# A second tile for the spread gates, new orders of the instructions, and separate orders for the first steps and for the end

## The chip, the cores and the metric

The kernel runs on one core of one Trainium2 chip. The core has a matrix engine (TensorE, PE in the profile), a vector engine (VectorE, DVE), an activation engine (ScalarE, ACT), a general engine (GpSimd, POOL) and a queue that issues transfers (SyncE, SP). The metric is the device time of one execution in microseconds (us); of several runs the median is taken.

## The reference

Everything is float32. `x` holds 16 images of 64 channels and 56 by 56 pixels. For every pixel the reference computes a gated 3x3 unfold, linear attention with a class token for each image, and a mixture of six experts of which the best two count.

```python
def _L0_tok_ref(x, W1, b1, W2, b2, W3, b3):
    t = _unfold3x3(x)                                       # [b, 3136, 576]
    h1 = relu(einsum('bld,dc->blc', t, W1) + b1)
    s = sigmoid(einsum('blc,cd->bld', h1, W2) + b2)
    return einsum('bld,dc->blc', t * s, W3) + b3

def linear_attention(x, w_qkv, w_out, b_out):
    q, k, v = split(x @ w_qkv)                              # 8 heads of 8
    q = elu(q) + 1; k = elu(k) + 1
    kv = einsum('bnhd,bnhm->bhdm', k, v)                    # over the whole image
    z = 1 / (einsum('bnhd,bhd->bnh', q, k.sum(axis=1)) + EPS_ATTN)
    return einsum('bnhd,bhdm,bnh->bnhm', q, kv, z).reshape(B, N, D) @ w_out + b_out
def _L0_attn_ref(x, ...):
    h = x + linear_attention(rmsnorm(x, w_norm1), ...)
    return h + rmsnorm(h, w_norm2)

def _L0_ffn_ref(features, ...):
    rh = relu(features @ router_w1 + router_b1)
    top_w, top_i = top_k(softmax(rh @ router_w2 + router_b2), 2)
    routing_weights = softmax(top_w)
    h1 = relu(einsum('bsd,edh->bseh', features, expert_w1) + expert_b1)
    h2 = relu(einsum('bseh,ehf->bsef', h1, expert_w2) + expert_b2)
    expert_out = einsum('bsef,efo->bseo', h2, expert_w3) + expert_b3
    return sum(take_along_axis(expert_out, top_i) * routing_weights)

h = _L0_tok_ref(x, ...)
h = concatenate([cls_tok, h], axis=1)                       # 3137 tokens
h = h + _L0_attn_ref(_layernorm(h), ...)
h = h + _L0_ffn_ref(_layernorm(h), ...)
```

## The kernel before

Two images are worked on together, one on the lower and one on the upper 64 partitions. Eight rows of pixels of such a pair are a block: 448 pixels, 56 blocks, and a 57th block that holds only the 8 columns of the class tokens. Since attention needs the sums over a whole image (7 blocks), the work of a block comes in two halves, some eight steps apart.

The first half of block s: `w1` and `hidden` (first layer of the gate), `w2` with `gate_tanh` and `gate_pixels` (nine units: matmul on PE, tanh on ACT, product on DVE), `w3` with `unfold_out`. One step later, for r = s, the normalisation and the keys: `center_a`, `square_a`, `var_mean_a`, `spread_u`, `q_prod`, `kv_prod`, `spread_hn`, `kv_outer`, `sum_kv`.

The second half, for block t or f: `attention`, `att_channels`, `out_proj`, `residual`; a norm that goes over PE, DVE, POOL and back (`mean_sq_b`, `rms_b_`, `spread_b`, `rms_normed`, `block_out`); a second one (`center_b`, `var_mean_b`, `variance_b`, `rstd_b_`, `spread_c`, `normed_b`) that gives the tile y. Then the experts: `router`, `router_relu` and `logits`; 21 small DVE instructions that choose the two experts (`gates_part` 0 to 10); `gates_channels` (PE) and `gates_copy` (ACT) turn the gates; SP saves them to device memory (`save_gates`) and reads them back, spread over 64 partitions each, into the tile `gate_sp` (`spread_gates`); `expert_h1` with `relu1`, `expert_h2` with `relu2`, `gate_hidden` (product with `gate_sp` on DVE), `expert_bias` and `expert_out`, `result` (DVE), `out_tokens`, `out_copy`, `store_out`.

All eight PSUM banks are shared. What matters here: all of the second half up to y goes over the one bank F6. `router`, `logits`, `gates_channels`, `expert_bias` and `expert_out` share the bank M0. `w1`/`w3` and `expert_h1` share L0, `w2` and `expert_h2` share S0 and S1. A matmul that takes a bank over waits for the reader of what was in it, and these waits are written out by hand.

Every engine executes its instructions in the order in which they are written, and there is no scheduler: one loop over 76 steps writes the order of each engine as a list of calls with guards. So the first ten steps have only first halves, and the last eleven only second halves, in the order that was made for a step with both. In the middle, SP issues in each step `save_gates`, `store_out`, `spread_gates` and, last, `load_x` for the step after next.

## Time and profile before

| | us |
|---|---|
| median of 3 runs | 2071.0 (2063.97 to 2075.6) |
| the profiled execution | 2064.24, of which its span is 2062.5 |
| PE busy | 1929.0 (94%) |
| DVE, ACT, POOL busy | 1295.1, 1086.0, 499.9 |
| first steps, 0 to 245.4 | 245.4, PE busy 207.2 |
| middle, 45 steps with both halves, 245.4 to 1767.9 | 1522.5, PE busy 1498.9 |
| end, from the 46th `result` to the 57th | 291.3, PE busy 222.5 |

The stages are read from the view of busy time by stretch. The end begins where the last block's first half is about to run out, at the `result` of block 46. PE's busy time also holds time at a lower clock: the granted clock is 1.00 (2.4 GHz) in the middle and 0.79 to 0.87 on the mean in the end.

### The profile page before, as it was taken

The numbers are of one execution on the slowest core, as the hardware profiler recorded it, in microseconds if no ns is written. First come the engines' busy times: TensorE is split into PE (matmuls) and PEld (weight loads), VectorE is DVE, ScalarE is ACT, GpSimd is POOL, SyncE is SP. The second block draws the span as 40 slices with busy tenths as digits, with TensorE's granted clock in tenths as the row PEclk, the third lists the DMA queues.
The fourth block names the chain that finished last, engine by engine and source line by source line (L and its number), as shares of the span: only waits on it lengthen the run. The fifth ranks groups of instructions, "written<-read, shape, count | busy, mean of one in ns | idle before, by whom it ended". The sixth has DMA issues, their size and how long they took to land.

```text
span 2062.5 us, 38206 instructions
## 1 busy us (share of the span) xinstructions
PE 1929.0 (94%) x13033; PEld 809.1 (39%) x13033; DVE 1295.1 (63%) x3687; ACT 1086.0 (53%) x2213; POOL 499.9 (24%) x346
## 2 busy tenths in 40 slices
PE   7888999999999999999999999999999999977775
PEld 2333344434444443444444444444444434333332
DVE  3455667576767676766667666767576767654553
ACT  3443555555555555555565655555555555543333
POOL 0112222222222222222222222222222222222120
PEclk9999999999999999999999999999999999978887
DMA  3121242424242423333333424242424232223222
GB/s 114 69 77 51 54 110 59 115 58 115 58 115 65 108 84 89 89 85 95 78 101 72 108 65 112 61 115 58 115 60 114 74 99 73 49 64 64 59 50 61
DMA packets 77184, 168.31 MB, mean 82 GB/s; under 512 B 6048, under 2 KB 62272, under 8 KB 76992
## 3 DMA queue, kind: packets, MB, share of 16 engines
q1 hardware_dynamic: 76992, 165.87, 31.0%
q8 instruction: 105, 1.72, 0.4%
q14 instruction: 87, 0.71, 0.1%
HBM read 151.80 MB, written 14.05 MB: 80 GB/s over the span
## 4 chain that ended last, share of the span: by engine, by line
issue 70%; POOL 19%; PE 8%; ACT 1%; DMA 1%; DVE 1%; POOLq 0%; SPq 0%; ACTq 0%; DVEq 0%
POOL rstd_b L877 4%; POOL rms_b L877 4%; POOL rstd_h L877 4%; POOL sum_b L899 3%; POOL h L915 3%; PE ps L352 2%; PE ps L324 2%; PE ps L368 1%; PE ps L386 0%; ACT th L701 0%; DMA gate_sp<-gates_d 0%; PE ps L371 0%; PE ps L400 0%; PE ps L443 0%; PE ps L631 0%
## 5 line engine op out<-in xcount | busy, mean ns | idle before, releaser
L701 ACT ACTIVATE th<-ps,b_half 128x448 f32<-128x448 f32 x504 | 300.5, 635 | 294.8 <-PE ps L352 247.3
L941 DVE SCALAR_TENSOR_TENSOR gated<-th,x_tile 128x448 f32<-128x448 f32 x504 | 307.6, 621 | 63.8 <-ACT th L701 37.7
L352 PE MATMUL ps<-h,packed 64*128 64x448 f32 x896 | 226.9, 582 | 30.9 <-ACT f L830 16.3
L1270 DVE TENSOR_TENSOR gh<-f,gate_sp 128x448 f32<-128x448 f32 (+1 forms) x342 | 190.6, 612 | 101.1 <-DMA gate_sp<-gates_d 88.5
L820 ACT ACTIVATE f<-ps,packed 128x448 f32<-128x448 f32 (+1 forms) x342 | 196.4, 627 | 107.5 <-PE ps L594 107.5
L830 ACT ACTIVATE f<-ps,packed 128x448 f32<-128x448 f32 (+1 forms) x342 | 201.6, 634 | 84.0 <-DVE gh L1270 82.8
L368 PE MATMUL ps<-gated,w_half 128*64 128x448 f32 x896 | 207.0, 562 | 0.0
L877 POOL TENSOR_TENSOR rstd_u<-var_u,exponent 112x8 f32<-112x8 f32 (+1 forms) x57 | 92.3, 1619 | 468.9 <-DVE var_u L967 468.9
L324 PE MATMUL ps<-x_tile,packed 128*64 128x448 f32 x896 | 185.2, 555 | 8.6 <-DMA x_tile<-x_rows 7.0
L594 PE MATMUL ps<-y,packed 64*128 64x448 f32 (+1 forms) x684 | 182.1, 610 | 2.9 <-ACT f L820 2.4
L946 DVE TENSOR_REDUCE sums_c<-ps 112x8 f32<-112x512 f32 (+1 forms) x57 | 39.0, 684 | 225.6 <-PE ps L379 225.6
L614 PE MATMUL ps<-f,packed 64*64 64x448 f32 (+1 forms) x1368 | 164.7, 551 | 9.4 <-ACT f L830 9.3
L631 PE MATMUL ps<-gh,packed 128*64 128x448 f32 (+1 forms) x684 | 163.9, 591 | 6.8 <-DVE gh L1270 6.5
L877 POOL TENSOR_TENSOR rms_b<-ms_b,exponent 112x8 f32<-112x8 f32 (+1 forms) x57 | 92.9, 1630 | 297.2 <-DVE ms_b L1123 297.2
L877 POOL TENSOR_TENSOR rstd_b<-var_b,exponent 112x8 f32<-112x8 f32 (+1 forms) x57 | 92.9, 1630 | 258.8 <-DVE var_b L1150 258.8
L899 POOL TENSOR_TENSOR sum_b<-ring,h 128x448 f32<-128x448 f32 x56 | 67.6, 1208 | 361.3 <-DVE h L1113 361.3
L718 ACT ACTIVATE xc_a<-ps 128x448 f32<-128x448 f32 (+1 forms) x57 | 30.6, 537 | 208.7 <-PE ps L400 208.7
L352 PEld LDWEIGHTS ps<-h,packed 64*128 64x128 f32 x896 | 69.8, 187 | 147.7 <-ACT th L701 58.2
L324 PEld LDWEIGHTS ps<-x_tile,packed 128*64 128x64 f32 x896 | 61.8, 139 | 98.0 <-issue 97.8
L915 POOL TENSOR_TENSOR h<-nrm_b,sum_b 128x448 f32<-128x448 f32 (+1 forms) x57 | 63.5, 1114 | 143.3 <-DVE nrm_b L1140 143.3
L877 POOL TENSOR_TENSOR rstd_h<-var_h,exponent 112x8 f32<-112x8 f32 (+1 forms) x57 | 92.3, 1619 | 0.0
L368 PEld LDWEIGHTS ps<-gated,w_half 128*64 128x64 f32 x896 | 49.5, 136 | 104.5 <-issue 62.4
(140 smaller groups left out, 3036.5 us busy)
## 6 DMA issues: line engine op xcount, KB each, us to landing
gate_sp<-gates_d SPq DMA_DIRECT2D x112, 672.0 KB, 7.6
x_tile<-x_rows SPq DMA_DIRECT2D x56, 696.0 KB, 5.4
x_tile<-x_rows SPq DMA_DIRECT2D x56, 580.0 KB, 3.9
out<-out_t SPq DMA_DIRECT2D x56, 224.0 KB, 5.2
gates_d<-gates_c SPq DMA_DIRECT2D x56, 21.0 KB
packed<-pack SPq DMA_DIRECT2D x1, 682.0 KB, 9.3
packed<-pack SPq DMA_DIRECT2D x1, 448.0 KB, 5.9
packed<-pack SPq DMA_DIRECT2D x1, 366.0 KB, 3.0
```

What stands on the lines that cost most here:

```text
L324: pe.matmul(as_rows(bank(L0, p0=64 * img, p1=64 * img + 64)), cst("w1", m * C, (m + 1) * C), x_view(s, 2 * m + img), start=(m == 0), stop= ...
L352: pe.matmul(bank(S0 + img), cst("w2", m * P, (m + 1) * P)[half(img)], h1[half(img), :], start=True, stop=True).then_inc(s_done, 1)
L368: pe.matmul(bank(L0, p0=64 * img, p1=64 * img + 64), w3_half[:, m * C:(m + 1) * C], gated[u % 4][:, :], start=(m == 0), stop=False).then_i ...
L594: pe.matmul(bank(L0 + img, n), cst("ew1", ep * P, (ep + 1) * P)[half(img)], y[f % 2][half(img), 0:n], start=True, stop=True).then_inc(fh1_ ...
L614: pe.matmul(ps[col, S0 + img, 0:n], cst("ew2", ep * C, (ep + 1) * C)[half(top)], f1[(2 * ep + img) % 4][half(top), 0:n], start=True, stop= ...
L631: pe.matmul(bank(M0, n, 64 * img, 64 * img + 64), cst("ew3", j * C, (j + 1) * C), gh[j % 4][:, 0:n], start=False, stop=(ep == 2)).then_inc ...
L701: act.activation(th[(u + s) % 4][:, :], bank(S0 + u % 2), ACT.Tanh, bias=b2_half[:, m:m + 1], scale=0.5).then_inc(th_set, 1)
L820: act.activation(f1[j % 4][:, 0:n], bank(L0 + j % 2, n), ACT.Relu, bias=cst("eb1")[:, j // 2:j // 2 + 1]).then_inc(f1_set, 1)
L830: act.activation(f2[j % 4][:, 0:n], bank(S0 + j % 2, n), ACT.Relu, bias=cst("eb2")[:, j:j + 1]).then_inc(f2_set, 1)
L877: return pool.tensor_tensor(dst[0:tw, 0:n], src[0:tw, 0:n], exponent[0:tw, 0:n], ALU.pow)
L941: dve.scalar_tensor_tensor(as_rows(gated[u % 4][:, :]), as_rows(th[(u + s) % 4][:, :]), 1.0, x_view(s, u), ALU.add, ALU.mult).then_inc(gat ...
L1270: dve.tensor_tensor(gh[j % 4][:, 0:n], f2[j % 4][:, 0:n], gate_sp[:, j % 2 * (E // 2) + j // 2, 0:n], ALU.mult).then_inc(gh_set, 1)
```

## The change

It does five things.

1. `gate_sp` becomes two tiles, used in turn. `spread_gates(f)` then waits only until the products of block f-2 have been made.
2. The loops over steps are replaced by written lists for the first steps, a loop over the steps with both halves (from step 11 or 12 to 55 or 56), and written lists for the end, on every engine. In the middle most neighbours stay; `att_channels` and `out_proj` move behind `kv_prod`, `w3(step,0)` and `w3(step,1)` stand together, `expert_bias` moves ahead of `w1`, and ACT's last two `relu2` move from the next step to the end of their own.
3. With the order, the waits that guard the banks are rewritten, many of them for single blocks of the end.
4. In the end (f from 50 on) `router(f)` waits only until the gates of block f-1 have been copied, no longer for `result(f-1)`; `gates_channels(f)` waits for `result(f-1)` instead, and `expert_bias(f)` until the logits of f+1 have been read. On F6, `att_channels`, `out_proj` and `mean_sq_b` of the next block go between the two norms of the present one.
5. The guards of the expert tiles (four f1, f2 and gh each) ask for exactly the last use of the tile (`earlier`).

The core of the diff:

```diff
-        gate_sp = sb("gate_sp", [P, E, N])
+        gate_sp = [sb(f"gate_sp{k}", [P, E, N]) for k in range(2)]
...
+        def earlier(k, j):
+            return k - (1 if j < 2 else 5 if j < 4 else 3)
...
-                if E * (f - 1) > 0:
-                    sp.wait_ge(gh_set, E * (f - 1))
+                if E * (f - 2) > 0:
+                    sp.wait_ge(gh_set, E * (f - 2))
...
-            for step in STEPS:
-                if 1 <= step - 10 <= CLS_T: save_gates(step - 10)
-                if 1 <= step - 12 <= CLS_T: store_out(step - 12)
-                if 1 <= step - 10 <= CLS_T: spread_gates(step - 10)
-                if 3 <= step + 2 <= BLOCKS: load_x(step + 2)
...
+            for step in range(11, 57):
+                if step - 11 >= 1: store_out(step - 11)
+                spread_gates(step - 10); save_gates(step - 9)
+                if step + 2 <= 56: load_x(step + 2)
...
             def att_channels(t):
                 pe.wait_ge(att_set, 2 * t)
-                if 1 <= t - 1:
+                if t == 1:
+                    pass
+                elif t == 49 or t == 51 or t == 53:
+                    pe.wait_ge(sumc_done, t - 1)
+                elif t == 52:
+                    pe.wait_ge(sumb_done, t - 1)
+                elif t >= 54:
+                    pe.wait_ge(nrm_set, t - 1)
+                else:
                     pe.wait_ge(y_set, t - 1)
...
             def router(f):
-                if 1 <= f - 1:
+                if f == 1:
+                    pass
+                elif f >= 50:
+                    pe.wait_ge(gatesc_set, f - 1)
+                else:
                     pe.wait_ge(res_set, f - 1)
...
             def gates_channels(f):
                 pe.wait_ge(gate_step, GATE_STEPS * f)
+                if f >= 50:
+                    pe.wait_ge(res_set, f - 1)
...
             def expert_bias(f):
                 pe.wait_ge(gatesc_set, f)
+                if 49 <= f <= 56:
+                    pe.wait_ge(gate_step, GATE_STEPS * (f + 1 - 1) + 1)
...
             def relu2(f, j):
-                if k - 2 - j % 2 > 0:
-                    act.wait_ge(gh_set, k - 2 - j % 2)
+                if earlier(k, j) > 0:
+                    act.wait_ge(gh_set, earlier(k, j))
```

Where the order moves, by the place that matters.

PE in the end, before: one whole block. `y` in the first row is `router`'s, `att` is `att_channels`, `rh` `logits`, `att_c` `out_proj`, `sq_b` `mean_sq_b`, `g_all` `gates_channels`, `res0` `out_tokens`.

```order
L545 MATMUL ps<-y1,packed 32x224 x4
L386 MATMUL ps<-packed,att 128x112 x4
L559 MATMUL ps<-packed,rh 112x12 x4
L508 MATMUL ps<-att_c,packed 64x448 x2
L379 MATMUL ps<-packed,sq_b 112x128 x4
L570 MATMUL ps<-packed,g_all 12x112 x4
L647 MATMUL ps<-packed,res0 112x128 x4
L594 MATMUL ps<-y1,packed 128x448 x2
L482 MATMUL ps<-kv_m1,ring1 112x72 x8
L386 MATMUL ps<-packed,rx_b 128x112 x4
```

The same engine in the end, after, from `gates_channels(f)` on; `y0` in the third row is already the router of block f+1, `h3_2` is `center_b`, `sq_c` `var_mean_b`, `gates_c` `expert_bias(f)`.

```order
L642 MATMUL ps<-packed,g_all 12x112 x4
L735 MATMUL ps<-packed,res0 112x128 x4
L612 MATMUL ps<-y0,packed 32x224 x4
L398 MATMUL ps<-packed,rx_b 128x112 x4
L674 MATMUL ps<-y1,packed 128x448 x2
L629 MATMUL ps<-packed,rh 112x12 x4
L398 MATMUL ps<-packed,att 128x112 x4
L674 MATMUL ps<-y1,packed 128x448 x2
L580 MATMUL ps<-h3_2,packed 64x448 x2
L517 MATMUL ps<-kv_m1,ring5 112x72 x8
L391 MATMUL ps<-packed,sq_c 112x128 x4
L704 MATMUL ps<-gates_c,packed 128x448
```

The router and the logits moved from the head of the chain of their own block to behind the gates of the block before, and the two norms of neighbouring blocks now stand between one another.

SP in the middle, before: one step, `save_gates` to `load_x`.

```order
L263 DMA gates_d0<-gates_c 12x448
L287 DMA out<-out_t0 112x2x256
L274 DMA gate_sp<-gates_d0 64x6x448 x2
L255 DMA x_tile0<-x_rows 128x1160
L255 DMA x_tile0<-x_rows 128x1392
```

SP in the middle, after.

```order
L264 DMA gates_d0<-gates_c 12x448
L256 DMA x_tile1<-x_rows 128x1160
L256 DMA x_tile1<-x_rows 128x1392
L288 DMA out<-out_t1 112x2x256
L275 DMA gate_sp0<-gates_d0 64x6x448 x2
```

The load of x moved between the saving and the spreading of the same gates; before, the load of the step stood just ahead of the save.

## Rows read from the trace of the kernel before

**Rows 1.** The page, slices of the span: PE's busy tenths and its granted clock.

```profile
PE   7888999999999999999999999999999999977775
...
PEclk9999999999999999999999999999999999978887
```

**Rows 2.** Busy time by stretch (start:end, length, busy and count by engine, clock, DMA).

```profile
75.90:155.90 80.00, 70.01 (x448) 27.04 (x448) 41.17 (x88) 35.67 (x73) 12.94 (x8) 1.00 0.19 66
155.90:245.40 89.50, 78.03 (x514) 32.80 (x514) 48.85 (x129) 38.00 (x79) 20.98 (x14) 0.92 0.21 60
379.60:1730.50 1350.90, 1330.14 (x9252) 560.47 (x9252) 907.96 (x2597) 768.83 (x1561) 355.14 (x240) 1.00 0.34 88
...
1767.90:1859.10 91.20, 77.57 (x494) 33.80 (x494) 53.99 (x163) 40.68 (x83) 22.12 (x16) 0.87 0.25 55
1859.10:1995.90 136.80, 104.55 (x590) 45.06 (x590) 70.99 (x211) 53.20 (x105) 27.77 (x20) 0.81 0.29 60
1995.90:2059.20 63.30, 40.39 (x249) 18.07 (x249) 26.84 (x103) 23.50 (x58) 7.33 (x8) 0.79 0.27 60
```

**Rows 3.** The same view for `hidden` (L693, once a step) alone.

```profile
379.60:1730.50 1350.90, 25.07 (x40) 1.00 0.34 88
```

**Rows 4.** Waits of PE, 379.6 to 1730.5, then 75.9 to 155.9 (total, times, longest).

```profile
PE ps L352 <- ACT f L830: 14.1, 32, 0.9
...
PE ps L352 <- ACT th L701: 5.0, 4, 1.2
PE ps L379 <- ACT sq_a L726: 4.4, 4, 1.1
```

**Rows 5.** Timeline of one middle step (start, length, what; idle before and its end).

```profile
918.36 2.23 DVE L1270 TENSOR_TENSOR gh<-f,gate_sp 128x448 f32<-128x448 f32 x4 [1.97 <-DMA gate_sp<-gates_d]
...
919.94 0.97 PE L631 MATMUL ps<-gh,packed 128*64 128x448 f32 x4
921.44 1.02 PE L352 MATMUL ps<-h,packed 64*128 64x448 f32 x4 [0.53 <-ACT f L830]
```

**Rows 6.** Timeline of SP in the same step: start and length of each issue.

```profile
902.89 0.84 SPq L255 DMA_DIRECT2D x_tile<-x_rows  x2
903.82 0.34 SPq L263 DMA_DIRECT2D gates_d<-gates_c  x1
...
908.87 1.42 SPq L274 DMA_DIRECT2D gate_sp<-gates_d  x2
```

**Rows 7.** Timeline of one block in the end, from one `result` to the next.

```profile
1913.90 0.62 DVE L1279 TENSOR_TENSOR res<-h,ps 128x448 f32<-128x448 f32 x1 [0.57 <-PE ps L631]
1914.67 0.58 PE L545 MATMUL ps<-y,packed 64*32 64x224 f32 x8 [0.84 <-DVE res L1279]
...
1919.91 1.10 PE L379 MATMUL ps<-packed,sq_b 128*112 128x128 f32 x4 [2.52 <-ACT sq_b L764]
...
1922.19 0.91 PE L570 MATMUL ps<-packed,g_all 112*12 112x112 f32 x4 [1.17 <-DVE g_all L1260]
...
1923.69 0.31 SPq L263 DMA_DIRECT2D gates_d<-gates_c  x1
...
1925.23 1.36 SPq L274 DMA_DIRECT2D gate_sp<-gates_d  x2
...
1941.23 0.62 DVE L1279 TENSOR_TENSOR res<-h,ps 128x448 f32<-128x448 f32 x1 [0.57 <-PE ps L631]
```

**Rows 8.** Busy time by stretch inside that block, where the clock is low.

```profile
1909.50:1912.90 3.40, 3.15 (x10) 0.76 (x10) 2.52 (x6) 1.16 (x2) 0.00 (x0) 0.51 0.00 0
...
1919.60:1926.40 6.80, 5.32 (x26) 3.55 (x28) 3.49 (x12) 2.22 (x6) 2.50 (x2) 0.50 0.14 38
```

**Rows 9.** The page, DMA issues: size and us from issue to landing.

```profile
gate_sp<-gates_d SPq DMA_DIRECT2D x112, 672.0 KB, 7.6
```

**Rows 10.** Groups by line, 1859.1 to 1995.9 (busy, mean ns | idle before).

```profile
L1270 DVE TENSOR_TENSOR gh<-f,gate_sp 128x448 f32<-128x448 f32 x30 | 16.9, 620 | 4.4 <-PE ps L631 4.4
L877 POOL TENSOR_TENSOR rms_b<-ms_b,exponent 112x8 f32<-112x8 f32 x5 | 8.2, 1647 | 12.8 <-DVE ms_b L1123 12.8
```

More of the change, by code:

```diff
@@ L27 @@
 CLS_T = BLOCKS + 1
-LAST_STEP = 76
 SLOTS = 10
@@ new lines, in _ @@
+            w2(9, 0); var_mean_a(8); att_channels(1); w2(9, 1); out_proj(1); w3(9, 0); w2(9, 2); w3(9, 1)
+            spread_u(8); mean_sq_b(1); w2(9, 3); kv_prod(8); q_prod(8); w2(9, 4); w3(9, 2); spread_b(1); w3(9, 3)
+            w3(9, 4); center_b(1); spread_hn(8); var_mean_b(1); w1(10, 0); w1(10, 1); w1(10, 2); kv_outer(8)
+            w1(10, 3); w1(10, 4); center_a(9); attention(2); w2(10, 0); spread_c(1); var_mean_a(9); router(1)
+            att_channels(2); logits(1); w2(10, 1); out_proj(2); w3(10, 0); w2(10, 2); w3(10, 1); spread_u(9)
@@ new lines, in _ @@
+            mean_sq_b(2); w2(10, 3); kv_prod(9); q_prod(9); w2(10, 4); w3(10, 2); spread_b(2); w3(10, 3); w3(10, 4)
+            expert_h1(1, 0); gates_channels(1); center_b(2); expert_h1(1, 1); expert_h2(1, 0); expert_h1(1, 2)
+            spread_hn(9); var_mean_b(2); w1(11, 0); w1(11, 1); expert_h2(1, 1); w1(11, 2); kv_outer(9); w1(11, 3)
+            w1(11, 4); center_a(10); attention(3); expert_bias(1); expert_h2(1, 2); expert_out(1, 0); spread_c(2)
+            var_mean_a(10); w2(11, 0); expert_out(1, 1); expert_out(1, 2); w2(11, 1); router(2); spread_u(10)
@@ new lines, in _ @@
+            center_a(56); expert_h2(47, 2); att_channels(49); expert_out(47, 0); spread_c(48); expert_out(47, 1)
+            expert_out(47, 2); out_proj(49); out_tokens(47); router(48); var_mean_a(56); logits(48); mean_sq_b(49)
+            expert_h1(48, 0); spread_u(56); expert_h2(48, 0); q_prod(56); kv_prod(56); spread_b(49)
+            gates_channels(48); center_b(49); spread_hn(56); expert_bias(48); var_mean_b(49); kv_outer(56)
+            expert_h1(48, 1); attention(50); spread_c(49); expert_h1(48, 2); expert_h2(48, 1); attention(51)
@@ new lines, in _ @@
+            att_channels(50); expert_h2(48, 2); out_proj(50); expert_h1(49, 0); expert_out(48, 0); mean_sq_b(50)
+            expert_out(48, 1); expert_out(48, 2); expert_h2(49, 0); out_tokens(48); router(49); spread_b(50)
+            logits(49); expert_h1(49, 1); attention(52); center_b(50); expert_h1(49, 2); var_mean_b(50)
+            expert_h2(49, 1); att_channels(51); out_proj(51); gates_channels(49); spread_c(50); expert_h2(49, 2)
+            mean_sq_b(51); router(50); expert_h1(50, 0); logits(50); att_channels(52); attention(53)
@@ new lines, in _ @@
+            expert_bias(49); spread_b(51); expert_h1(50, 1); out_proj(52); expert_h1(50, 2); center_b(51)
+            var_mean_b(51); expert_out(49, 0); expert_out(49, 1); mean_sq_b(52); expert_out(49, 2); spread_c(51)
+            gates_channels(50); out_tokens(49); router(51); spread_b(52); logits(51); expert_h2(50, 0); center_b(52)
+            attention(54); var_mean_b(52); expert_bias(50); expert_h1(51, 0); expert_h2(50, 1); att_channels(53)
+            out_proj(53); expert_h2(50, 2); spread_c(52); expert_out(50, 0); expert_out(50, 1); mean_sq_b(53)
@@ new lines, in _ @@
+            expert_out(50, 2); expert_h2(51, 0); gates_channels(51); out_tokens(50); router(52); spread_b(53)
+            expert_h1(51, 1); logits(52); att_channels(54); expert_h1(51, 2); center_b(53); attention(55)
+            var_mean_b(53); expert_bias(51); out_proj(54); expert_h2(51, 1); expert_h1(52, 0); spread_c(53)
+            expert_h2(51, 2); expert_out(51, 0); expert_out(51, 1); mean_sq_b(54); expert_out(51, 2)
+            expert_h2(52, 0); gates_channels(52); out_tokens(51); router(53); spread_b(54); expert_h1(52, 1)
@@ new lines, in _ @@
+            logits(53); att_channels(55); expert_h1(52, 2); center_b(54); attention(56); var_mean_b(54)
+            expert_bias(52); out_proj(55); expert_h2(52, 1); expert_h1(53, 0); spread_c(54); expert_h2(52, 2)
+            expert_out(52, 0); expert_out(52, 1); mean_sq_b(55); expert_out(52, 2); expert_h2(53, 0)
+            gates_channels(53); out_tokens(52); router(54); spread_b(55); expert_h1(53, 1); logits(54)
+            att_channels(56); expert_h1(53, 2); center_b(55); expert_bias(53); var_mean_b(55); expert_h1(54, 0)
@@ new lines, in _ @@
+            center_b(57); out_tokens(54); var_mean_b(57); router(56); logits(56); expert_h1(55, 1); expert_bias(55)
+            spread_c(57); expert_h1(55, 2); expert_h2(55, 0); expert_h2(55, 1); expert_h1(56, 0); expert_h2(55, 2)
+            expert_out(55, 0); expert_out(55, 1); expert_out(55, 2); expert_h2(56, 0); gates_channels(56)
+            out_tokens(55); router(57); expert_h1(56, 1); expert_h1(56, 2); logits(57); expert_h2(56, 1)
+            expert_bias(56); expert_h2(56, 2); expert_h1(57, 0); expert_h1(57, 1); expert_h1(57, 2)
@@ L687, in _ @@
+            expert_out(56, 0); expert_out(56, 1); expert_out(56, 2); expert_h2(57, 0); gates_channels(57)
+            out_tokens(56); expert_bias(57); expert_h2(57, 1); expert_h2(57, 2); expert_out(57, 0)
+            expert_out(57, 1); expert_out(57, 2); out_tokens(57)
         @block.scalar
```

527 lines of the change are left out of this document (371 added, 156 removed).

## The prediction

> **What bounds the kernel now.** I read the busy time by stretch first, since the share of the page is a mean over stages with different limits. It shows three of them [rows 1, 2].
>
> In the middle PE is the bound: 40 steps take 1350.9 us, 33.77 us each, with PE busy for 33.25 us of it at full clock [rows 2, 3]. Only 0.52 us a step are idle. The waits of PE name one place: the second layer of the gate (`w2(step,0)`, L352) waits for `relu2` on ACT (L830), 14.1 us over the 40 steps, 0.35 us each [rows 4]. Behind `relu2` stand the products `gate_hidden`, which waited for the transfer of the gates until 918.36; PE's wait follows at 921.44 [rows 5].
>
> In the first steps a step takes 20.0 us (80.0 us for four), PE busy 17.5 us, and the waits are those of one chain through ACT: 5.0 and 4.4 us in four steps [rows 2, 4].
>
> In the end, 291.3 us from the 46th `result` to the 57th, PE is busy for 77.57 + 104.55 + 40.39 = 222.5 us, at a granted clock of 0.79 to 0.87 on the mean [rows 2]. There the order in which a block's work is written is the bound. From one `result` to the next pass 1941.23 - 1913.90 = 27.3 us, and PE waits for DVE's `result`, for the square that follows the residual (2.52 us) and for the last of the gates (1.17 us) [rows 7]. Nothing of the neighbouring blocks stands between them on PE.
>
> **The end, part by part.** What PE must do there: a clock of 0.87, 0.81 and 0.79 on the mean means that 26%, 38% and 42% of the three stretches ran at the lower level (1.2 GHz), 24 + 52 + 27 = 102 us. In two such stretches PE was busy for 3.15 of 3.40 and 5.32 of 6.80 us, 83% [rows 8]. So some 85 us of the 222.5 are worth half at full clock, and the work is about 222.5 - 42 = 180 us. For one full block: 104.55 / 5 = 20.9 us busy, of which 8.5 us at the lower level, leaves 16.7 us.
>
> The change sets the next block's router, logits and norms between the stations of a block. Three limits are left for a full block.
>
> First, PE: 16.7 us.
>
> Second, the chain over bank M0, which still closes through the new wait of `gates_channels` for `result`: from `gates_channels` at 1922.19 to the issue of the spreading at 1925.23 are 3.0 us, then 7.6 us to landing, six products of 16.9 / 30 = 0.56 us (3.4), the last pair of `expert_out` with its hop about 1 us, `result` 0.62 us: 15.6 us [rows 7, 9, 10]. Router, logits and the choice of the experts (1914.67 to 1922.19 with their waits, 7.5 us) leave it, and that is the core of the gain.
>
> Third, DVE, which is in order and is given all of block f+1's choice of experts ahead of block f's products. It is busy for 70.99 / 5 = 14.2 us a block [rows 2]; it must wait for the router and the logits of f+1 (about 3.5 us behind `gates_channels`), and for the attention two places on. Walking through the written order with the durations of this block, the first product comes some 13 us behind `gates_channels`, and six products, one normalisation, one sum and `result` (3.4 + 0.6 + 0.8 + 0.6) close the round at 18.5 us.
>
> I take DVE's 18.5 us for blocks 50 to 55, now five at 27.3 and one at 25.8. The chain over F6, with the two POOL powers of 1.65 us [rows 10], comes to about 16 and is covered. Blocks 47 to 49 still wait for the `result` before them and carry the rest of the first half; walking through them I get 30, 28 and 27 us, 85 instead of 91.2. Block 56 has no neighbour to cover the transfer: 17 us. Block 57 is the class tokens' alone, as now 12.5 us. Sum: 85 + 6 x 18.5 + 17 + 12.5 = 225.5; now 291.3. I take off 63 us rather than 66, for hops that I did not see.
>
> The bounds: PE's 180 us and an uncovered last block of 12.5 leave 99 us at the most. At the least, blocks 50 to 55 stay at 24 us by waits that I overlook: 33 us less gain, some 30 us.
>
> **The clock in the end.** In the first steps PE idles 2.5 us in 20, in pieces of up to 1.2 us, and the granted clock is 1.00 all the same [rows 2, 4]. At 16.7 of 18.5 us the end would be busier than that, with shorter pieces, so I count PE at full clock. The Trainium skill speaks against it (TensorE: Matmul & The Clock Gate, section A second HAM failure mode: psum-queue depth-cycling): a kernel that goes through PSUM banks in turn idles briefly and often between groups, and its clock goes to and fro. By that rule the interleaved end would keep its low stretches; the first of the rivals gives its time.
>
> **The middle, part by part.** The amount of PE work is the same, and counting the written row I find 18 changes between matmuls over 64 and over 128 rows before and after, so PE's time by itself does not move. What moves is waiting. The wait of 0.35 us goes: `w2(step,0)` now stands behind `relu2` of the step before. Against it I see three short new ones from the written order and the durations of rows 5: `w2(step,2)` follows the logits at once and must wait for two tanh with a relu between them (about 0.35 us); `var_mean_a` waits for a square that now stands behind two `relu2` (0.2); `center_b` waits for POOL somewhat longer (0.2). Some of them will swallow each other. I take 0.2 us a step less, 45 x 0.2 = 9 us; the bounds are all idle time gone (45 x 0.52 = 23 us less) and the new ones on top of the old (45 x 0.3 = 14 us more).
>
> The second `gate_sp` is worth nothing by itself: in the middle the spreading waits today for the landing of the save, not for the products, and in the end `gates_channels(f)` waits for `result(f-1)`, behind which all products of f-1 lie. What counts in the middle is the queue. The save was issued 0.93 us behind the load of x and took 908.87 - 903.82 = 5.05 us; in the end, without that load, 1925.23 - 1923.69 = 1.54 us [rows 6, 7]. After the change the save goes first and the load stands between save and spreading. The three transfers stay the same in sum, so the gates land about as long behind `gates_channels` as now, 1 us sooner at best. Their users on DVE are the products and, now behind three of them, `spread_c`; by my walk they have 0.3 us to spare.
>
> **The first steps.** `hidden` goes ahead of the copy and the square on ACT, which takes away the wait of 1.1 us a step [rows 4]; but PE then waits for `hidden` itself (0.9), the product ahead of `w3(s,0)`, which now comes before `w2(s,2)` (1.1), and the next `w1` waits for `unfold_out` (0.3). I get 19.5 instead of 20.0 us, 8 steps, 4 us; steps 9 to 11 with PE idle for 89.5 - 78.0 = 11.5 us and a clock of 0.92 [rows 2] I give 1 us. Bounds: 8 x 2.5 us = 20 us less, and nothing.
>
> **The sum** against the profiled execution: 2064.24 - 63 - 9 - 5 = 1987 us. The median of the runs shown stands 7 us above that execution, which is near the lowest of the three; I add 3 us for it, 1990 us.
>
> **The rivals.** First, the clock stays low in the end. For it speaks that each low stretch now follows waits of 1 to 2.5 us [rows 7, 8]; against it the first steps. With the same share of low time (10.2 of 27.3 us, 37%) in a round of 18.5 us, PE loses 18.5 x 0.37 x 0.83 / 2 = 2.8 us, over 9 rounds about 25: 2015 us. Chance 0.13.
>
> Second, the change does not do what it says in the end: DVE, in order, waits in block f+1's choice of experts while block f's products stand ready behind it, and the round stays at 24 us. For it speaks that DVE waits today at each station; against it that the stations now have other work between them. 1990 + 6 x 5.5 = 2023 us. Chance 0.12.
>
> Third, slower: the gates arrive late in every middle step because the spreading now queues behind the load of x, and `expert_out` and `spread_c` on PE both wait for DVE. The price is the load's share of the queue, up to the 3.5 us between 5.05 and 1.54 [rows 6, 7], times 45: 158 us, 2148 us. It decides from 1.5 us a step on (68 us of gain elsewhere over 45 steps). Against it speaks that the load went ahead of save and spreading all along. Chance 0.04.
>
> **How the numbers follow.** The forecast has the remaining 0.71. Its own range, by the bounds of the three terms, of which not all meet, is 1945 to 2010. The range of 8 in 10 reaches up over the first two rivals: 1945 to 2030. About 0.5% is what a measurement of this kernel can tell from no change, 10 us; faster by more than that are the forecast and nearly all of the first two rivals, 0.94; within it 0.03; slower 0.03.
>
> **What would show it.** In the changed profile the `result`s of blocks 50 to 55 should follow each other in 18 to 20 us (now 27.3), with a clock above 0.95 from there to block 55; the waits of PE for the square of the residual should be gone. In the middle a step should take 33.3 to 33.8 us, with PE's wait for `relu2` gone and small ones for tanh ahead of `w2(step,2)`. In the first steps 19 to 20 us. I am wrong if a middle step moves by more than 0.5 us either way, which 45 steps turn into over 20 us, or if the end's round stays above 22 us.

## The result, and the profile after

The changed kernel takes 1933.5 us (median of 4 runs, 1930.0 to 1935.2); the kernel before takes 2067.5 us (4 runs, 2060.0 to 2075.6). The ratio is 0.936, 95% interval 0.933 to 0.938: 134 us less. Foreseen were 1990 us and 1945 to 2030, so the sign was right and the time lies 11.5 us below the range.

Where the time went is read from the `result`s on VectorE, which cut the span into the three stages of the prediction (profiled executions, 2064.2 and 1934.8 us):

| stage | before | after | difference | foreseen |
|---|---|---|---|---|
| to the first `result` | 249.4 | 229.9 | -19.5 | -5 |
| `result` 1 to 46 (45 middle steps) | 1518.5 | 1465.9 | -52.6 | -9 |
| `result` 46 to 57 (the end) | 291.2 | 234.0 | -57.2 | -63 |

The end, the main term, came within 6 us of its forecast. The middle gave six times the term it had, and the first steps four times.

The page of the kernel after, which answers to [rows 1]: only the last two of the 40 slices have a mean granted clock below 0.9.

```profile
PE   7899999999999999999999999999999999998886
...
PEclk9999999999999999999999999999999999999987
```

Busy time by stretch of the kernel after, which answers to [rows 2] (start:end, length, then busy time and count of PE, PEld, DVE, ACT, POOL, then the granted clock): four first steps, the others, the middle, and the end in three pieces.

```profile
70.60:146.70 76.10, 68.12 (x448) 26.86 (x448) 40.72 (x88) 35.79 (x72) 12.95 (x8) 1.00 0.20 70
146.70:229.90 83.20, 74.31 (x528) 31.06 (x528) 54.41 (x136) 41.48 (x83) 23.16 (x15) 1.00 0.22 65
229.90:1695.80 1465.90, 1450.88 (x10400) 624.17 (x10402) 1020.30 (x2917) 868.65 (x1755) 400.75 (x272) 1.00 0.35 91
1695.80:1785.00 89.20, 79.37 (x590) 35.94 (x589) 66.33 (x205) 46.45 (x96) 31.07 (x21) 0.98 0.25 56
1785.00:1882.90 97.90, 84.21 (x546) 35.02 (x548) 65.95 (x204) 49.01 (x100) 28.38 (x21) 0.93 0.38 84
1882.90:1929.70 46.80, 34.37 (x199) 12.82 (x199) 16.96 (x67) 20.08 (x50) 0.89 (x2) 0.75 0.35 76
```

The third line holds the surprise. Over 45 steps PE is busy for 1450.88 / 45 = 32.24 us a step. Before it was 33.25 us [rows 2]. The idle time went from 0.52 to 0.33 us. So 1.0 of the 1.2 us by which a middle step became shorter are PE's own working time, which the prediction had held to be the same.

The timeline shows where. In the kernel before, `out_proj` (L508) and `w2(step,4)` (L356), both products of 64 by 64, stand five microseconds apart, and each holds PE from its start to the next start: 929.58 - 928.78 = 0.80 us and 934.80 - 933.90 = 0.90 us (start, length, what; kernel before, PE).

```profile
928.78 0.97 PE L508 MATMUL ps<-att_c,packed 64*64 64x448 f32 x4
929.58 0.92 PE L416 MATMUL ps<-u_a,wq_n 64*64 64x448 f32 x4
930.43 1.13 PE L443 MATMUL ps<-wkv_n,u_a 64*112 64x128 f32 x16
...
933.90 0.97 PE L356 MATMUL ps<-h,packed 64*64 64x448 f32 x4
934.80 0.60 PE L368 MATMUL ps<-gated,w_half 128*64 128x448 f32 x2
```

In the kernel after they are written one behind the other (L553 and L368), and their instructions overlap: from 924.38 to 925.31 are 0.93 us for both (kernel after, PE).

```profile
923.66 0.97 PE L432 MATMUL ps<-u_a,wq_n 64*64 64x448 f32 x4
924.38 0.59 PE L368 MATMUL ps<-h,packed 64*64 64x448 f32 x2
924.46 0.54 PE L553 MATMUL ps<-att_c,packed 64*64 64x448 f32 x2
924.80 0.54 PE L368 MATMUL ps<-h,packed 64*64 64x448 f32 x2
924.84 0.54 PE L553 MATMUL ps<-att_c,packed 64*64 64x448 f32 x2
925.31 1.72 PE L380 MATMUL ps<-gated,w_half 128*64 128x448 f32 x8
926.97 0.55 PE L642 MATMUL ps<-packed,g_all 112*12 112x112 f32 x4
```

`out_proj` reads rows of one half and writes the same half; `w2(step,4)` reads one half and writes the other. Between them they use all four quadrants of the array. The Trainium skill (TensorEngine Tiling (Array Packing), section Tiling Modes) has four independent tiles of 64 by 64, and the trace agrees: 0.93 us for two products that cost 1.70 us apart. Standing side by side is not enough for it: in the kernel before, `out_proj` is followed at once by `q_prod` (L416), which also writes the half that it reads, and the two cost 0.80 + 0.85 us, one after the other. The overlap could have been read before the change: in the kernel before, `center_a` (L400) and `w1(step,4)` (L328) stood side by side, from 916.36 to 917.16, 0.80 us for both (kernel before, PE).

```profile
916.36 0.59 PE L400 MATMUL ps<-ring,packed 64*64 64x448 f32 x2
916.37 0.59 PE L328 MATMUL ps<-x_tile,packed 64*64 64x448 f32 x2
916.78 0.54 PE L400 MATMUL ps<-ring,packed 64*64 64x448 f32 x2
916.80 0.54 PE L328 MATMUL ps<-x_tile,packed 64*64 64x448 f32 x2
917.16 0.56 PE L614 MATMUL ps<-f,packed 64*64 64x448 f32 x4
```

### The profile page after: what moved, and what is told of

Same layout as the page of the kernel before. It is cut to its first block, busy times and chain, and to the rows that moved or that the text cites. A ratio compares the mean times of both kernels' runs of the same rounds, so it can differ in the third digit from the quotient of the medians.

```text
span 1933.0 us, 38307 instructions
## 1 busy us (share of the span) xinstructions
PE 1847.3 (96%) x13033; PEld 786.1 (41%) x13033; DVE 1293.6 (67%) x3687; ACT 1088.2 (56%) x2213; POOL 505.3 (26%) x346
## 4 chain that ended last, share of the span: by engine, by line
issue 70%; POOL 20%; PE 5%; DVE 2%; DMA 2%; ACT 1%; POOLq 0%; SPq 0%; DVEq 0%; ACTq 0%
POOL rstd_h L1072 4%; POOL rms_b L1072 4%; POOL rstd_b L1072 4%; POOL sum_b L1094 3%; POOL h L1110 3%; PE ps L713 1%; DMA gate_sp<-gates_d 1%; POOL rstd_u L1072 1%; PE ps L674 1%; PE ps L694 1%; DVE gh L1469 1%; PE ps L398 0%; PE ps L334 0%; DMA x_tile<-x_rows 0%; DMA gates_d<-gates_c 0%
## 5 line engine op out<-in xcount | busy, mean ns | idle before, releaser
L1141 DVE SCALAR_TENSOR_TENSOR gated<-th,x_tile 128x448 f32<-128x448 f32 x504 | 312.1, 622 | 29.5 <-ACT th L840 14.5
L1469 DVE TENSOR_TENSOR gh<-f,gate_sp 128x448 f32<-128x448 f32 (+1 forms) x342 | 194.6, 615 | 128.0 <-DMA gate_sp<-gates_d 102.2
L364 PE MATMUL ps<-h,packed 64*128 64x448 f32 x896 | 229.0, 588 | 13.1 <-ACT th L840 6.2
L380 PE MATMUL ps<-gated,w_half 128*64 128x448 f32 x896 | 195.7, 553 | 1.2 <-DVE gated L1141 1.2
L674 PE MATMUL ps<-y,packed 64*128 64x448 f32 (+1 forms) x684 | 174.7, 588 | 6.8 <-ACT f L959 4.9
L694 PE MATMUL ps<-f,packed 64*64 64x448 f32 (+1 forms) x1368 | 173.5, 572 | 5.1 <-ACT f L969 3.5
L713 PE MATMUL ps<-gh,packed 128*64 128x448 f32 (+1 forms) x684 | 157.5, 567 | 7.6 <-DVE gh L1469 6.9
L694 PEld LDWEIGHTS ps<-f,packed 64*64 64x64 f32 x1368 | 37.3, 134 | 116.1 <-issue 112.0
```

Of the source, the lines that this page charges most:

```text
L364: pe.matmul(bank(S0 + img), cst("w2", m * P, (m + 1) * P)[half(img)], h1[half(img), :], start=True, stop=True).then_inc(s_done, 1)
L380: pe.matmul(bank(L0, p0=64 * img, p1=64 * img + 64), w3_half[:, m * C:(m + 1) * C], gated[u % 4][:, :], start=(m == 0), stop=False).then_i ...
L674: pe.matmul(bank(L0 + img, n), cst("ew1", ep * P, (ep + 1) * P)[half(img)], y[f % 2][half(img), 0:n], start=True, stop=True).then_inc(fh1_ ...
L694: pe.matmul(ps[col, S0 + img, 0:n], cst("ew2", ep * C, (ep + 1) * C)[half(top)], f1[(2 * ep + img) % 4][half(top), 0:n], start=True, stop= ...
L713: pe.matmul(bank(M0, n, 64 * img, 64 * img + 64), cst("ew3", j * C, (j + 1) * C), gh[j % 4][:, 0:n], start=False, stop=(ep == 2)).then_inc ...
L1141: dve.scalar_tensor_tensor(as_rows(gated[u % 4][:, :]), as_rows(th[(u + s) % 4][:, :]), 1.0, x_view(s, u), ALU.add, ALU.mult).then_inc(gat ...
```

## The experiments

Two questions: does the pair make the middle's gain, or the waits that went; and what made the first steps shorter. All times are medians; results 1 to 46 and the first `result` are read from each run's own trace. In the last columns, PE's busy time in the window 400 to 1600 us is scaled to one mean middle step (share of the 1200 us times the step), and the rest of the step is idle. The runs on the first steps (e2, e4, e12) and on the gate tile (e7) are told below.

| run | time | first `result` | `result` 1 to 46 | mean step | PE busy | PE idle |
|---|---|---|---|---|---|---|
| before | 2067.5 | 249.4 | 1518.5 | 33.74 | 33.20 | 0.54 |
| after | 1933.5 | 229.9 | 1465.9 | 32.57 | 32.23 | 0.34 |
| e1, pair split | 1982.0 | 230.4 | 1513.2 | 33.63 | 33.28 | 0.35 |
| e3, `relu2` late | 1968.4 | 230.1 | 1505.1 | 33.45 | 32.27 | 1.18 |
| e5, attention later | 1924.1 | 230.6 | 1455.9 | 32.35 | 32.06 | 0.29 |
| e6, two pairs | 1977.1 | 231.5 | 1503.9 | 33.42 | 31.90 | 1.52 |
| e10, two pairs, again | 1962.7 | 231.4 | 1491.3 | 33.14 | 32.22 | 0.92 |
| e8, load ahead | 1993.0 | 231.0 | 1513.4 | 33.63 | 32.30 | 1.33 |
| e9, before + pair | 2072.8 | 250.6 | 1525.1 | 33.89 | 32.93 | 0.96 |
| e11, before + pair, again | 2074.9 | 250.2 | 1526.0 | 33.91 | 32.56 | 1.35 |
| e13, before + save ahead | 2044.9 | 246.2 | 1503.0 | 33.40 | 33.17 | 0.23 |
| e14, before + both | 2070.0 | 245.9 | 1524.7 | 33.88 | 32.57 | 1.31 |
| e15, the middle alone | 2041.3 | 253.8 | 1474.1 | 32.76 | 32.23 | 0.53 |

**The pair split (e1).** One product of 128 rows goes between the two.

```diff
-  q_prod(step - 1); out_proj(step - 8); w2(step, 4); w3(step, 2); w3(step, 3)
+  q_prod(step - 1); out_proj(step - 8); w3(step, 2); w2(step, 4); w3(step, 3)
```

> The changed kernel with one product of the gates, w3(step, 2), put between out_proj and w2(step, 4) in the middle steps, so that these two 64x64 products no longer stand side by side; nothing else is moved. Theory of the pair: the two work in opposite quadrants of the array and run together (0.94 us for both, 1.70 us apart), so the middle step goes from 32.27 to 33.0-33.2 us, 45 steps cost 34 to 41 us, and the time is about 1968 to 1975 us. Rival, the waits that went away made the middle step shorter: at most 0.2 us per step come back, 1933 to 1942 us.

1982.0 us, ratio to before 0.959 (0.956 to 0.962): 48 us of the 134 are gone again, 47.3 of them in the middle, and PE's busy time is back at 33.28 us while its idle time did not move. The two products take 0.85 and 0.90 us again (timeline of e1, PE).

```profile
944.88 0.97 PE L432 MATMUL ps<-u_a,wq_n 64*64 64x448 f32 x4
945.68 0.92 PE L553 MATMUL ps<-att_c,packed 64*64 64x448 f32 x4
946.53 0.97 PE L380 MATMUL ps<-gated,w_half 128*64 128x448 f32 x4
947.44 0.97 PE L368 MATMUL ps<-h,packed 64*64 64x448 f32 x4
948.34 0.97 PE L380 MATMUL ps<-gated,w_half 128*64 128x448 f32 x4
949.24 0.55 PE L642 MATMUL ps<-packed,g_all 112*12 112x112 f32 x4
```

That is 0.82 us more; the step grew by 1.05. The rest lies beside it, from start to next start in the two timelines: the two `w3` products that were cut apart take 0.91 + 0.90 = 1.81 us instead of 1.66, and `q_prod` ahead of the pair takes 0.80 instead of 0.72. Together that is 1.05 us. The theory of the pair stands, and it was undersized by what lies beside the pair.

**The pair in the first steps (e2), `hidden` (e4), both (e12).**

```diff
-  kv_prod(0); q_prod(0); w2(1, 4)        # e2, e12: in steps 1 to 10
+  q_prod(0); kv_prod(0); w2(1, 4)
-  hidden(1); center_a(0); square_a(0)    # e4, e12: in steps 1 to 10
+  center_a(0); square_a(0); hidden(1)
```

> The changed kernel with q_prod and kv_prod exchanged in the first ten steps, so that q_prod no longer stands beside w2(s, 4); the middle and the end are as changed. Theory of the pair: about 0.4 us per step come back, the first result moves from 229.9 to 233-235 us and the time to about 1937. Rival, a first step is a chain through TensorE, ScalarE and VectorE in which TensorE's time is hidden (it idles 2 of 19 us): the first result stays at 229-231 us.

> The changed kernel with hidden behind center_a and square_a on ScalarE in the first ten steps, as before the change. Theory: a first step's chain begins with hidden, so 0.8 to 1.0 us per step come back, the first result moves from 229.9 to 238-240 us, the time to about 1942-1944. Rival, the first steps became shorter through TensorE's pair and the clock: the first result stays at 229-232 us and the time at 1932-1937.

> The changed kernel with both things undone in the first ten steps: q_prod and kv_prod exchanged (no pair), and hidden behind center_a and square_a. If the two add up, the first result is at 229.9 + 4.7 + 10.3 = 245 us and the time about 1948; if they hide one another, at 240-242 us; if they explain all of the first steps, with the stretches of half clock that the kernel before has there, at 249 us.

1938.2, 1946.1 and 1948.6 us. The first `result` came at 234.6 us without the pair (+4.7), at 240.2 us with `hidden` behind (+10.3), and at 243.0 us with both (+13.1). Each is real. They seem to hide one another by 2 us, but e4 alone of the three has a stretch at the lower clock there (75.8 to 82.6 us, granted clock 0.50), and by the starts of `hidden` that step took 22.5 us where its neighbours took 20.0. From start to start a step at full clock takes 19.0 us after, 19.7 in e2, 20.0 in e4 and 20.6 in e12: 0.7, 1.0 and 1.6 us more, so the two add up. PE's waits show it for `hidden`: three waits of 1.7 us lie in this window of e4, where the kernel after has four of 0.75 us (e4, 75.9 to 155.9; engine, line, releaser: total, times, longest).

```profile
PE ps L364 <- ACT h L832: 5.1, 3, 1.7
```

6.4 us of the 19.5 are not explained by these two. In the first steps of the kernel before the granted clock was at the lower level (1.2 GHz) in three stretches of 6.8 us, from 35.5, 158.4 and 202.8 us on; after the change and in e12 in none. The first of them lies in a step of 23.0 us among steps of 20.0, the second in one of 25.0 us, which at full clock, in e9, takes 22.1. At 3 us for each of the three, an estimate from these steps, they are worth some 9 us. The other moves of the first lists go both ways: at full clock a step of the kernel before takes 20.0 us against 20.6 in e12, while the steps 8 and 9, where the second halves set in, took 56.4 us before and 45.2 in e12. No run takes the clock and these moves apart.

**The late `relu2` (e3).**

```diff
-  center_a(step - 1); square_a(step - 1); hidden(step); ...; relu2(step - 9, 4); relu2(step - 9, 5)
+  center_a(step - 1); square_a(step - 1); relu2(step - 10, 4); hidden(step); relu2(step - 10, 5); ...
```

> The changed kernel with relu2(f, 4) and relu2(f, 5) back at their old places in the middle steps, around hidden of the next step. Theory: w2(step, 0) waits for relu2(f, 5) again, 0.35 to 0.45 us per step, 16 to 20 us in 45 steps, about 1950 to 1954 us. Rival: the wait only moves to another place in the step as it does now with hidden first, and the time stays at 1931 to 1938 us.

1968.4 us, 35 more than after, twice what was expected: the wait of `w2(step,0)` for `relu2` is back and longer than the 0.35 us of [rows 4] (waits of PE, e3).

```profile
PE ps L364 <- ACT f L969: 32.2, 37, 0.9
```

32.2 / 37 = 0.87 us each. Undoing the pair and undoing this cost 47 + 39 us in the middle, more than its whole gain of 52.6. Some 6 of the 39 us are two more steps with a stretch at the lower clock than the profile of the kernel after has (37.3 us each, where the others at image ends take 34.4); the rest still makes 80. So the parts are no sum.

**The pair put into the kernel before (e9, e11).** `out_proj` goes beside `w2(step-1,4)`; the residual, its square and `mean_sq_b` go back with it, and in e11 `w3(.,4)` goes behind `mean_sq_b` and `out_tokens` too.

```diff
-  out_proj(step - 9); q_prod; kv_prod; w2(., 3); w3(., 1); w3(., 2); w2(., 4); w3(., 3); mean_sq_b; ...
+  q_prod; kv_prod; w2(., 3); w3(., 1); w3(., 2); out_proj(step - 9); w2(., 4); w3(., 3); ...
```

> The kernel before with the pair alone: out_proj put beside w2(step - 1, 4), with residual, square_b and mean_sq_b moved back as far as its later result asks; one gate tile, the old first steps, the old end. Theory of the pair: 0.6 to 0.9 us less per middle step, 27 to 40 us, 2028-2041 us against 2067. Rival: without the other moves of the change the later out_proj turns into waits on the b-chain, and the time is 2060 or more.

> The kernel before with the pair, and now w3(step - 1, 4) too behind mean_sq_b and out_tokens (as the changed kernel has it), since in the first version w3(., 4) waited 0.58 us per step for the last gated pixels of VectorE. Theory: the pair's gain was turned into that wait and comes out here, 0.4 to 0.7 us per middle step, 18 to 32 us, 2037-2052 us. Rival: other waits or switches between forms of products take it again, 2060 or more.

2072.8 and 2074.9 us, ratios 1.001 (0.999 to 1.003) and 1.003 (1.001 to 1.005). In both the theory failed and the rival came true. The pair overlapped, and PE's busy time fell by 0.3 and 0.6 us a step, but the idle time grew by more. In e9 it is the wait for the last gated pixels on VectorE, 0.58 us at 907.22 and 22.9 us over 39 steps (timeline of e9, PE).

```profile
903.53 0.59 PE L508 MATMUL ps<-att_c,packed 64*64 64x448 f32 x2
903.60 0.59 PE L356 MATMUL ps<-h,packed 64*64 64x448 f32 x2
903.96 0.54 PE L508 MATMUL ps<-att_c,packed 64*64 64x448 f32 x2
904.03 0.54 PE L356 MATMUL ps<-h,packed 64*64 64x448 f32 x2
...
907.22 0.59 PE L371 MATMUL ps<-gated,w_half 64*64 64x448 f32 x2 [0.58 <-DVE gated L942]
```

In e11 it is the square of the residual, which now comes late, and the sum of kv (waits of PE, e11).

```profile
PE ps L379 <- ACT sq_b L765: 25.9, 39, 0.9
PE ps L594 <- DVE kv_sum L1050: 17.3, 39, 0.4
```

**The queue of the gates (e8, e13, e14).** In the changed middle the save of the next gates stands ahead of the load of x on the DMA queue. e8 puts it behind again; e13 puts it ahead in the kernel before and changes nothing else; e14 is e11 with that exchange.

```diff
-  store_out(step - 11); spread_gates(step - 10); save_gates(step - 9); load_x(step + 2)   # after
+  store_out(step - 11); spread_gates(step - 10); load_x(step + 2); save_gates(step - 9)   # e8
```

> The changed kernel with the load of x ahead of the save of the next block's gates in the middle steps on the DMA queue. Theory, the prediction's third rival: the save then waits behind the load, the gates arrive late and every middle step becomes longer, by 1 us or more, 1980 us or more. Rival: the load's wait is over by the time that the gates are ready, and the time stays at 1930-1940.

> The kernel before with one exchange only: on the DMA queue the save of the next block's gates goes ahead of the load of x; one gate tile and all other orders as before. Theory of the gates: in the kernel before the gates come late behind the load (VectorE waits for their spread tile, then ScalarE, then TensorE at w2(step, 0), 0.35 to 0.5 us per step), so 0.3 to 0.5 us per middle step go, 14 to 22 us, 2045-2053 us. Rival: another chain stands right behind that wait and the time stays at 2060-2070.

> The kernel before with the pair (out_proj beside w2, w3(., 4) behind mean_sq_b and out_tokens) and the save ahead of the load of x. Theory: the pair alone changed nothing because the late gates set the round of a middle step, at 33.4 to 33.8 us whatever TensorE saves; with the gates early as well the pair comes out, 0.9 to 1.3 us per step, 40 to 58 us, 2010-2027 us. Rival: it is the orders on VectorE and ScalarE that hold the step, and the time stays above 2045.

e8 took 1993.0 us, 60 more than after (47.5 in the middle of its profiled execution): PE waits for the products with the gates, and VectorE for the transfer (waits of PE, then of DVE, e8; in the kernel after the first is 0.2 us in all).

```profile
PE ps L714 <- DVE gh L1470: 36.6, 35, 2.2
...
DVE gh L1470 <- DMA gate_sp<-gates_d: 139.7, 39, 4.9
```

e13 took 2044.9 us, ratio 0.987 (0.984 to 0.989): one exchanged line gives some 23 us in the kernel before, of which 15.5 lie in the middle of its profiled execution, and the wait of [rows 4] goes from 14.1 to 3.9 us (waits of PE, e13).

```profile
PE ps L352 <- ACT f L830: 3.9, 10, 0.9
```

e14 shows no difference from before, 1.001 (0.999 to 1.003). So the late gates were not what ate the pair's gain; e14 waits as e11 does (25.8 and 17.3 us at the same two places). Beside e13 it is 25 us slower: with the gates early, the pair and the moves that go with it are a loss in the old orders.

**The middle alone (e15).** The changed middle orders of all four engines, put as loop bodies into the kernel before and run through all steps; one gate tile.

> The kernel before with the changed middle orders of TensorE, ScalarE, VectorE and the DMA queue, run through all steps, and nothing else: one gate tile, no lists of their own for the first steps and the end. If the middle's gain is the orders' own, the middle step is 32.3 us and results 1 to 46 take 1465-1475 us instead of 1518, the first result and the end are within 15 us of the kernel before, and the time is 2010-2030. If the second tile or the new first steps are needed for it, the middle step stays above 33 us.

Results 1 to 46 take 1474.1 us, 44 of the 52.6 us, with PE busy for 32.23 us as after. The end takes 311.6 us in these orders, 20 more than before and 78 more than with the lists of its own, and so the whole takes 2041.3 us and not the 2010 to 2030 expected. So the orders of the middle make its gain, neither the second tile nor the first steps do, and the end needs its lists.

**One gate tile (e7).** The guard of `spread_gates` goes back with it.

```diff
-  gate_sp = [sb(f"gate_sp{k}", [P, E, N]) for k in range(2)]
+  gate_sp = sb("gate_sp", [P, E, N])
```

> The changed kernel with one tile for the spread gates instead of two (and the guard that goes with it); all orders as changed. Theory, as in the prediction: the second tile is worth nothing by itself, since a block's products with the gates end long before the next block's gates are spread: 1930-1938 us. Rival: the transfer, which takes 9.6 us in the changed kernel, then starts later in the rounds of the end, which are 19 us, and is waited for: 2 us or more per round, 1950-1960.

1938.4 us, ratio 0.935 (0.932 to 0.938) against 0.936 for two tiles. The second tile gives nothing that can be measured.

**Attention later (e5).** In the kernel after every seventh middle step is 1.3 us longer (33.6 us). PE idles there for 0.96 us ahead of `attention`. The view names no releaser; VectorE makes the sums of the image ready just then, its last instruction for them starting at 374.31 (timeline of the kernel after, PE, then DVE).

```profile
373.01 0.69 PE L480 MATMUL ps<-v_tok,k_tok 112*64 112x65 f32 x16
374.66 0.29 PE L511 MATMUL ps<-cls_q,kv_m 64*64 64x1 f32 x4 [0.96 <-issue]
...
374.31 0.25 DVE L1268 TENSOR_SCALAR k_m<-packed,kv_sum 128x64 f32<-128x64 f32 x1
```

The diff shows TensorE's order; on VectorE the steps of `attention` move behind `rms_normed`.

```diff
-  kv_outer(step - 1); attention(step - 7); expert_h1(step - 9, 0); expert_bias(step - 9); spread_b(step - 8)
+  kv_outer(step - 1); expert_bias(step - 9); expert_h1(step - 9, 0); spread_b(step - 8); attention(step - 7)
```

> The changed kernel with attention put behind expert_bias, expert_h1(f, 0) and spread_b in the middle steps, and its VectorE steps (denominators to attended) behind rms_normed. Theory: every seventh middle step is 1.3 us longer than the others because TensorE waits 0.96 us at attention for the kv of an image that VectorE has only just finished, and one such idle in the changed kernel is followed by 6.9 us at half clock; with 2.3 us of other products ahead of attention both are gone: 6 x 1.3 us and about 3.5 us, so the middle goes from 1465.8 to 1454-1458 us and the time to 1920-1927. Rival: the seventh step is longer by its own work (its products with cls), and the time stays at 1930-1937.

1924.1 us, ratio 0.928 (0.926 to 0.930): faster than both kernels, as the theory had it. The seventh steps take 32.5 us, the middle 1455.9.

**A second pair (e6, e10).** `w2(step,4)` beside `q_prod`, and `out_proj` beside `w3(step,4)`. The diff shows e6 on TensorE; the steps behind `out_proj` move back on ScalarE and VectorE too, and e10 moves more of them.

```diff
-  q_prod; out_proj; w2(step, 4); w3(step, 2); w3(step, 3); ...; out_tokens; w3(step, 4); kv_outer; ...
+  q_prod; w2(step, 4); w3(step, 2); w3(step, 3); ...; out_tokens; out_proj; w3(step, 4); kv_outer; ...
```

> The changed kernel with a second pair of 64x64 products side by side in the middle steps: w2(step, 4) beside q_prod, and out_proj, moved behind out_tokens, beside w3(step, 4); the steps of the b-chain behind out_proj (mean_sq_b to var_mean_b) are moved back with it, attention behind expert_h1(f, 0). Theory of the pair: 0.6 to 0.9 us per step, 27 to 40 us, and about 10 us from the image ends, so the middle step is 31.4-31.7 us and the time 1885-1900. Rival: the b-chain, now later against the next step's router, turns into waits of 0.5 us or more, and the time is 1915 or more.

> The kernel with two pairs again, with the waits that its first version showed moved: the products of VectorE with the gates ahead of variance_b, spread_c behind w2(step, 0), the query's elu and the last gated pixels ahead of the keys' elu, out_tokens behind the pair. Theory: both pairs ran together in the first version (0.90 and 0.91 us), and 1.2 us of waits ate the gain, of which 0.8 us or more go: the middle step is 31.6-32.4 us and the time 1900-1930. Rival: VectorE, which is without a gap for 10 us around the pairs, passes the waits on to other places, the step stays at 32.8 or more and the time at 1950 or more.

1977.1 and 1962.7 us, both slower than after. Both pairs overlap in e6 (907.70 to 908.61 and 912.02 to 912.93, 0.91 us each), yet the step is 33.4 us: PE has four waits that the kernel after does not have, 1.4 us a step together. The first, for `spread_c`, is of the norms behind the later `out_proj`; the others are for the products with the gates, for `relu1` (12.3 us) and for the query's elu (10.3 us; waits of PE, e6).

```profile
PE ps L398 <- DVE rx_c L1150: 17.7, 39, 0.5
PE ps L713 <- DVE gh L1468: 16.7, 39, 0.4
```

In e10 one long wait is left, for the square in `var_mean_a` (19.4 us in 40), and 0.3 us for `relu1`; there PE's busy time is no less than after, though both pairs overlap. The other products got longer by what the second pair saved. The traces of e6 and e10 have four more changes a step between products over 64 and over 128 rows than the kernel after; that these are the cause is argued, and no run measured them by themselves.

## Why the prediction was right and wrong

**The end: right.** Foreseen -63, measured -57.2. The `result`s of blocks 50 to 55 follow each other in 19.3, 18.8, 19.5, 19.0, 21.3 and 20.2 us (foreseen 18.5, before 27.3): four of the six within the 18 to 20 us that were named. The limit was the one that was named, VectorE in order: in block 51 the first product with the gates starts 13.1 us behind `gates_channels` (foreseen some 13), VectorE does not idle before it, and its gates had landed a microsecond earlier. PE is busy for 84.21 / 5 = 16.8 us a block (foreseen 16.7, at full clock). That block, from `result` to `result` (kernel after, VectorE and PE):

```profile
1804.36 0.62 DVE L1478 TENSOR_TENSOR res<-h,ps 128x448 f32<-128x448 f32 x1 [0.16 <-PE ps L713]
1805.13 0.55 PE L642 MATMUL ps<-packed,g_all 112*12 112x112 f32 x4
...
1818.20 2.23 DVE L1469 TENSOR_TENSOR gh<-f,gate_sp 128x448 f32<-128x448 f32 x4
...
1823.12 0.62 DVE L1478 TENSOR_TENSOR res<-h,ps 128x448 f32<-128x448 f32 x1 [0.16 <-PE ps L713]
```

Blocks 47 to 49 take 89.2 us for 85, block 56 18.1 for 17, block 57 8.5 for 12.5. The second rival (24 us) fell. How much of the gain is the order's and how much the clock's, no run tells apart.

**The clock in the end: between the forecast and the first rival.** 0.98 and 0.93 to block 54, where above 0.95 was asked, and 0.75 in the last three blocks. One stretch of 13.7 us at the lower level, with PE busy for 11.36 of it, lies in the round of 21.3 us (kernel after).

```profile
1868.70:1882.40 13.70, 11.36 (x41) 3.00 (x37) 7.08 (x25) 4.98 (x10) 1.71 (x2) 0.50 0.33 63
```

The rule of the Trainium skill cited there is borne out in part: the clock goes to and fro in the last three blocks, and ahead of them it falls twice, at 1780.0 and at 1868.7. The rival's 25 us did not come: the whole term is 6 us short of its forecast. The forecast's own ground was weaker than it looked: it took the first steps for a stretch at full clock, and [rows 2] and [rows 4] show there the window 75.9 to 155.9, while ahead of it and behind it the same trace has the three low stretches named above.

**The middle: wrong.** The step that failed is "The amount of PE work is the same ..., so PE's time by itself does not move". It counted each product at the duration that it has alone and the changes between forms, and did not look at which products become neighbours. The count itself was right: both traces have 18 changes a step between products over 64 and over 128 rows. PE's busy time fell by 1.0 us a step, 45 us, and e1 gives it back by splitting one pair. The forecast's own bound for the middle, all idle time gone, was 23 us; without the 44 us by which the middle went past its term the time would lie inside the range. The text named the sign of it ("wrong if a middle step moves by more than 0.5 us"): it moved by 1.2.

The waits were only partly seen. That of `relu2` went, as foreseen. The three new ones of 0.2 to 0.35 us did not come. One that was not seen did, at the image ends, about 10 us by e5. Beside one wait of 0.2 us it is all that PE waits for in the middle (waits of PE, kernel after, 229.9 to 1695.8).

```profile
PE ps L511 <- issue: 5.8, 6, 1.0
```

**The queue: the size was right, the weight was not.** The gates were to land "1 us sooner at best"; over the middle they land 0.4 us earlier behind `gates_channels` (medians 15.0 and 15.4 us; 16.6 in e8). The text made nothing of it. e13 shows some 23 us for that exchange alone, 15.5 of them in the middle, since `gate_hidden`, `relu2` and `w2(step,0)` stand behind it in a row. The third rival had the mechanism and the place, but on the other side: the load between save and spreading did no harm, the load ahead of the save did (e8).

**The second gate tile: right**, worth nothing by itself (e7).

**The first steps: wrong in size.** -19.5 instead of -5. The chain through `hidden` was named and set at 0.5 us a step; by e4 it is worth 1.0 us a step at full clock, some 8 us in all without the slow step of e4. The other side of the walk through the order was too dear: PE's wait for `hidden` was to be 0.9 us and is 3.0 / 4 = 0.75; the one ahead of `w3(s,0)`, foreseen at 1.1, is 0.7 / 4 = 0.2 (waits of PE, kernel after, 70.6 to 146.7).

```profile
PE ps L364 <- ACT h L832: 3.0, 4, 0.7
...
PE ps L380 <- DVE gated L1141: 0.7, 4, 0.2
```

The pair of `q_prod` and `w2(s,4)` (4.7 us, e2) was not seen, by the same step that failed in the middle. And the last of the first steps, given 1 us, gave far more: from `hidden` of block 8 to the first `result` it is 249.4 - 155.9 = 93.5 us before and 83.2 after, and two of the three low stretches of the kernel before lie there.

What stays open: why the pair gives 47 us in the changed orders and nothing in the old ones is shown only in part. e9, e11 and e14 name the waits that take its place, each on work that VectorE and ScalarE do late; e15 shows that the changed orders of all engines together are enough. Which single move on VectorE or ScalarE frees it was not tried. Nor was the end's list taken apart.

## What to carry to other kernels

Where TensorE is the bound, read the order for neighbours too: two products of 64 by 64 that use opposite quadrants cost about as much as one when they stand side by side (0.93 us here, against 1.70), and any timeline where two such lines interleave shows their price. A gain on the busiest engine counts only if the chains of the others leave room: here the same pair was worth 47 us in one set of orders and nothing in another, so a move has to be tried with the moves that go with it. And the save of a step through device memory (save, spread) belonged ahead of a load that has time: 23 us in one kernel here and 60 in the other.

## What the runs showed of the hardware

PE can run at the lower level (1.2 GHz) for a stretch in which it is busy all the time. In the kernel after, PE idled for 0.96 us at 373.7, and from 377.1 to 383.9 the granted clock was 0.50 with PE busy for all of it; that step took 36.5 us, where the other steps at image ends took mostly 33.6 and the steps between them 32.3 (busy time by stretch, kernel after).

```profile
373.00:375.00 2.00, 1.04 (x28) 0.91 (x26) 0.92 (x5) 0.64 (x1) 1.65 (x1) 1.00 0.82 211
377.10:383.90 6.80, 6.80 (x22) 1.94 (x20) 1.89 (x7) 3.20 (x6) 1.13 (x1) 0.50 1.05 239
```

Such stretches came behind one of the six image ends here, behind one in e1, e2, e7 and e15, two in e4 and e12 and three in e3, and behind none in e5, where that idle time is gone. So 1 us of idle time cost 1.3 us in most of these steps and 4.2 in some (36.5 - 32.3). The idle time alone does not bring it about: between results 1 and 46 of e8 PE idles 34 times for 0.9 us or more, and the trace has one low stretch there, of 3.4 us. What else it takes, no run shows.
